# Weight slabs loaded as bf16 by GpSimd, folds moved beside other work, and the inverse of the softmax sums split in two

**Trace summary.** The page is one execution under the profiler, slowest core; times in us unless marked ns, Lnnn a source line. Parts: engine busy times, 40 slices in busy tenths (PEclk is TensorE's granted clock), DMA queues, the critical chain, the costliest instruction groups (busy, mean ns, idle before and its releaser), DMA issues.

```text
span 2182.0 us, 36746 instructions; the slowest of 8 cores (2170.2 to 2182.0 us)
## 1 busy us (share of the span) xinstructions
PE 1785.3 (82%) x13578; PEld 621.0 (28%) x13578; DVE 1169.1 (54%) x2038; ACT 1315.3 (60%) x985; POOL 332.0 (15%) x582
## 2 busy tenths in 40 slices
PE   3666878888887888888887888888887878888777
PEld 0222222323233232323233233332323223222222
DVE  5446555645546565646456654645555655643334
ACT  1233576767764466766774556676775456676772
POOL 0111221211112121111111221121111211010000
PEclk9778999999999899999999999999999989998999
DMA  7447121214123132313214122312314031111211
GB/s 227 129 156 222 35 68 54 69 64 126 49 76 95 54 87 78 93 54 107 78 54 116 54 78 83 97 54 76 110 44 126 35 78 61 42 40 40 78 39 68
DMA packets 65025, 179.62 MB, mean 82 GB/s; under 512 B 5970, under 2 KB 26706, under 8 KB 64852
## 3 DMA queue, kind: packets, MB, share of 16 engines
q1 hardware_dynamic: 47956, 160.50, 21.2%
q0 software_dynamic: 16896, 16.78, 5.1%
HBM read 126.92 MB, written 67.11 MB: 89 GB/s over the span
## 4 chain that ended last, share of the span: by engine, by line
PE 55%; ACT 18%; DVE 13%; issue 10%; DMA 2%; POOL 1%; SPq 0%; DVEq 0%; ACTq 0%; POOLq 0%
ACT PT L1045 16%; PE PS L584 9%; PE PS L654 8%; PE PS L637 8%; PE PS L561 8%; PE PS L680 5%; PE PS L628 5%; PE PS L617 4%; PE PS L685 3%; DVE bn L821 3%; DVE w_sb L877 2%; DVE ln_sb L839 2%; PE PS L626 1%; PE PS L573 1%; DMA x_sb<-ffnT 1%
## 5 line engine op out<-in xcount | busy, mean ns | idle before, releaser
L1045 ACT ACTIVATE PT<-PS,bexp 128x2048 bf16<-128x2048 f32 (+3 forms) x640 | 1094.3, 1710 | 612.7 <-PE PS L654 591.1
L654 PE MATMUL PS<-q_sb,k_sb 32*128 32x512 bf16 (+3 forms) x2560 | 239.2, 361 | 152.2 <-ACT PT L1045 151.1
L584 PE MATMUL PS<-lnT,wqk_w 128*128 128x512 bf16 x1024 | 276.8, 407 | 54.4 <-DVE wqk_w L954 15.7
L561 PE MATMUL PS<-me_w,xT_sb 128*128 128x512 bf16 x1024 | 277.7, 406 | 39.4 <-DVE x_sb L848 29.6
L637 PE MATMUL PS<-me_w,lnT 128*128 128x512 bf16 x1024 | 259.4, 384 | 13.4 <-DVE w_sb L877 5.9
L680 PE MATMUL PS<-PT,v_sb 128*32 128x512 bf16 (+3 forms) x2560 | 240.8, 366 | 18.5 <-DVE PT L924 15.3
L821 DVE BATCH_NORM_STATS2 bn<-x_sb 128x6 f32<-128x512 f32 x384 | 244.7, 679 | 3.3 <-DMA x_sb<-x 0.9
L685 PE MATMUL PS<-PT,consts_sb 128*32 128x512 bf16 (+3 forms) x2560 | 234.9, 356 | 0.0
L877 DVE SCALAR_TENSOR_TENSOR u_sb<-PS,bqk,cos_sb 128x512 bf16<-128x512 f32 x128 | 95.8, 748 | 212.4 <-PE PS L584 212.4
L503 POOL TENSOR_SCALAR vv<-mv 128x1 f32<-128x1 f32 x192 | 41.0, 214 | 985.8 <-DVE mv L824 984.9
L654 PEld LDWEIGHTS PS<-q_sb,k_sb 32*128 32x128 bf16 x2560 | 71.8, 91 | 417.3 <-issue 414.4
(11 more groups left out here) (87 smaller groups left out, 1551.8 us busy)
## 6 DMA issues: line engine op xcount, KB each, us to landing
x_sb<-x SPq DMA_DIRECT2D x64, 512.0 KB, 5.1
x_d<-x_sb SPq DMA_DIRECT2D x64, 512.0 KB, 2.9
x_sb<-x_d SPq DMA_DIRECT2D x64, 512.0 KB, 3.5
out<-x_sb SPq DMA_DIRECT2D x64, 512.0 KB, 2.7
xT_sb<-xT POOLq DMA_DIRECT2D x32, 512.0 KB, 9.8
x_sb<-w_attn SPq DMA_DIRECT2D x24, 512.0 KB, 4.9
x_sb<-ffnT SPq DMA_DIRECT2D x8, 512.0 KB, 17.9
x_sb<-cprojT SPq DMA_DIRECT2D x8, 512.0 KB, 7.7
```

The source lines that it names most:

```text
L561: mm = pe.matmul(bank(bk), xT3[:, d, 128 * j:128 * j + 128], me_w[:, 1024 * d + 512 * h:1024 * d + 512 * h + 512], start=(d == 0), stop=(d ...
L584: mm = pe.matmul(bank(bk), wqk_w[:, 1024 * d + 128 * m:1024 * d + 128 * m + 128], lnT2_3[:, d, :], start=(d == 0), stop=(d == 7))
L654: mm = pe.matmul(PS[:, 512 * r + off:512 * r + 512], k_sb[32 * r:32 * r + 32, 2048 * kt + T * g + 128 * (c % 4): 2048 * kt + T * g + 128 * ...
L1045: act.activation(PT4[:, e % 3, :, off:], PS3[:, 0:4, off:], AF.Exp, bias=bexp[:, b:b + 1]).then_inc(*K.up("act_done", ("exp", n, i)))
```

**Timings so far.**

| | before |
|---|---|
| measured, median of 3 | 2180.42 us |
| profiled execution, its time / span of its slowest core | 2183.53 / 2182.0 us |
| PE, DVE, ACT, POOL busy | 1785.3, 1169.1, 1315.3, 332.0 us |
| chain that ended last | PE 55%, ACT 18%, DVE 13%, issue 10% |
| granted TensorE clock, mean of the core | 0.947 |
| first L561 (F1) / first L584 (QK) matmul | 37.04 / 80.39 us |
| value projections of tile 0 (L617), wait ahead of them | 145.02 to 154.53 us, 5.75 us |
| first score matmul (L654) | 166.62 us |
| last x load of the chain lands, next DVE work on it | 176.38 us |
| casts of slabs, 16 on ACT (L1068) / 16 on DVE (L943) | 16.7 / 16.0 us busy |
| PE waiting for ACT's exponential (L654 <- L1045) | 151.1 us in 198 waits |
| ACT waiting for scores (L1045 <- L654) | 591.1 us |

**Reference program.**

```python
x = x + 0.5 * ffn(layernorm(x))                  # x: 32 x 2048 x 1024
x = x + attn(layernorm(x))
x = x + 0.5 * ffn(layernorm(x))

def ffn(x):                                      # R = 64
    return x @ weight.T + x.reshape(..., 16, 64).sum(-2) @ disha
def attn(x):                                     # 16 heads of 64, latent L = 32
    q, k, v = heads(x @ c_attn_w.T + c_attn_b)
    q, k, v = q @ q2l_w.T + q2l_b, k @ kv2l_w.T + kv2l_b, v @ kv2l_w.T + kv2l_b
    q, k = rope(q), rope(k)
    att = softmax(causal((q @ wqk_w.T + wqk_b) @ k.T * L ** -0.5))
    return heads_back(att @ v @ l2o_w.T + l2o_b) @ cproj_w.T + cproj_b
```

**Modification.** Nothing is cast by VectorE or ScalarE: GpSimd's DMAs write the slabs as bf16 into buffers that are not yet in use. SyncE therefore loads the x rows 4 and 5 right behind the first ones. Folds 0 to 7 (two slabs each, with one ScalarE eviction for both) stand behind the eight `F1` units of tile 0, folds 8 to 11 and the value projections between the `QK` units. The output's fold becomes ten units (`CF`, `CE`) among the fill of stage 1, beside the attention of tile 1, and takes its PSUM banks in turn with the other units. Ln stays where it was in ScalarE's order, its Exp comes one chunk later, and `ymul` with it. For later tiles `V` units 1 to 3 stand a little earlier. The first tile's xT load waits for the third block of the feed-forward's weight, the slabs for the sixth.

```diff
         o += [("T2", 2), ("ap2", 3), ("T2", 3)]
         for m in range(8):
-            o += [("fold", m), ("QK", m)] + ([("R", m - 1)] if m > 0 else [])
+            o += [("QK", m)] + ([("fold", 8 + (m - 1) // 2)] if m % 2 else []) + ([("R", m - 1)] if m > 0 else [])
             o += [("NQ",)] if m == 5 else []
-        o += [("fold", 8), ("R", 7), ("fold", 9), ("NK",), ("fold", 10), ("MB",), ("fold", 11)]
-        o += [("V", j) for j in range(4)] + [("fold", f) for f in range(12, 16)] + [("ceff",)]
+        o += [("V", 0), ("R", 7), ("V", 1), ("NK",), ("V", 2), ("MB",), ("V", 3)]
+        for m, k in enumerate([k for k in o if k[0] == "F1"]):
+            o.insert(o.index(k) + 1, ("fold", m))
     else:
-        o += [("V", 0), ("T2", 2), ("ap2", 3), ("T2", 3)]
+        o += [("V", 0), ("T2", 2), ("ap2", 3), ("V", 1), ("T2", 3)]
         o += [("QK", 0), ("QK", 1), ("R", 0), ("QK", 2), ("R", 1), ("QK", 3), ("R", 2), ("QK", 4), ("R", 3),
-              ("QK", 5), ("R", 4), ("NQ",), ("QK", 6), ("R", 5), ("QK", 7), ("R", 6), ("V", 1), ("R", 7), ("V", 2),
-              ("NK",), ("V", 3), ("MB",)]
+              ("QK", 5), ("R", 4), ("NQ",), ("QK", 6), ("R", 5), ("QK", 7), ("R", 6), ("V", 2), ("R", 7), ("V", 3),
+              ("NK",), ("MB",)]
...
+def _project():
+
+    return [("CF", 0, g, h) for g in range(4) for h in range(2)] + [("CE", 0, 0), ("CE", 0, 1)]
...
+    if s == (1 if nt >= 3 else 0):
+        behind = _project()
...
+            o.append(("rinv", s - 1, 3))
+        if c == (1 if nt >= 3 else 0) and s > 0:
             o.append(("ymul", s - 1, 3))
...
             if c % n == 1 and c > n:
+                o.append(("rinv", s, c // n - 1))
+            if c % n == 2 and c > n:
                 o.append(("ymul", s, c // n - 1))
...
+    def slab(k):
+
+        if k < 2:
+            return lnT3[:, 1024 * k:1024 * k + 1024]
+        if k < 6:
+            return PT[:, 1024 * (k - 2):1024 * (k - 2) + 1024]
+        if k < 12:
+            return y_sb[:, 1024 * (k - 6):1024 * (k - 6) + 1024]
+        if k < 14:
+            return q_sb[:, 2048 + 1024 * (k - 12):2048 + 1024 * (k - 12) + 1024]
+        if k < 16:
+            return sq_sb[:, 1024 * (k - 14):1024 * (k - 14) + 1024]
+        if k < 24:
+            kv, i = (k_sb, k - 16) if k < 20 else (v_sb, k - 20)
+            return kv[:, 2048 + 1024 * i:2048 + 1024 * i + 1024]
+        kv, i = (k_sb, k - 24) if k < 28 else (v_sb, k - 28)
+        return kv[:, 3 * 2048 + 1024 * i:3 * 2048 + 1024 * i + 1024]
...
-        def slab(k):
-            before = slab_use(k)
-            if before is not None:
-                K.wait_ge(sy, "sync", caster(before)[1], ("cast", before))
-            else:
-                K.wait_ge(sy, "sync", "dve_done", ("me", min(7, SLAB[k] - 3)))
-            src = d_wattn[128 * k:128 * k + 128, :] if k < 24 else d_cpT[128 * (k - 24):128 * (k - 24) + 128, :]
-            sy.dma_start(out=x_sb[:, 1024 * SLAB[k]:1024 * SLAB[k] + 1024], in_=src).then_inc(
-                *K.up("xin%d" % SLAB[k], ("slab", k), 16))
 
         sy.dma_start(out=disha[:, 0:1024], in_=d_disha2).then_inc(*K.up("disha_in", 0, 16))
         sy.dma_start(out=consts[:], in_=d_consts).then_inc(*K.up("const_in", 0, 16))
@@ -428,15 +436,11 @@
         load_rope(0)
         K.wait_ge(sy, "sync", "dve_done", ("me", 0))
         load_x(3)
-        for k in range(32):
-            slab(k)
-        K.wait_ge(sy, "sync", "dve_done", "smalls")
-        sy.dma_start(out=r_sb[0:1, :], in_=d_cpb[:, 0:512]).then_inc(*K.up("cpb_in", 0, 16))
-        sy.dma_start(out=yraw[0:1, :], in_=d_cpb[:, 512:1024]).then_inc(*K.up("cpb_in", 0, 16))
-        last = {SLAB[k]: k for k in range(32)}
         for i in range(4, min(NXA, NSUB)):
-            K.wait_ge(sy, "sync", caster(last[i])[1], ("cast", last[i]))
+            K.wait_ge(sy, "sync", "dve_done", ("me", i - 3))
             load_x(i)
+        K.wait_ge(sy, "sync", "pe_done", ("fold", 0))
+        sy.dma_start(out=cpb[0:1, 0:1024], in_=d_cpb).then_inc(*K.up("cpb_in", 0, 16))
...
+        def load_slab(k):
+            src = d_wattn[128 * k:128 * k + 128, :] if k < 24 else d_cpT[128 * (k - 24):128 * (k - 24) + 128, :]
+            pool.dma_start(out=slab(k), in_=src).then_inc(
+                *K.up("w_in%d" % (k // 2) if k < 24 else "cp_in", ("slab", k // 2), 16))
+
+        K.wait_ge(pool, "pool", "me_in2", 0)
         load_xT(0)
+        K.wait_ge(pool, "pool", "me_in5", 0)
+        for k in range(24):
+            load_slab(k)
         for k in plan:
             if k[0] in ("st1", "st2", "st3"):
                 rstd(*k)
+            elif k == ("fold", 0, 8):
+                for i in range(24, 32):
+                    load_slab(i)
...
+            bk = 2 + 2 * (f % 2)
+            K.wait_ge(pe, "pe", "w_in%d" % f, ("slab", f))
+            if f >= 2:
+                K.wait_ge(pe, "pe", "act_done", ("fold", f - 2))
+            else:
+                K.wait_ge(pe, "pe", "dve_done", "biases")
             for k in (2 * f, 2 * f + 1):
-                K.wait_ge(pe, "pe", caster(k)[1], ("cast", k))
-                if k < 24:
-                    bk = 2 + k % 2
-                    if k >= 2:
-                        K.wait_ge(pe, "pe", caster(k - 1)[1], ("fold", k - 2))
-                    else:
-                        K.wait_ge(pe, "pe", "dve_done", "biases")
-                    for c in range(8):
-                        mm = pe.matmul(PS[:, 512 * bk + 64 * c:512 * bk + 64 * c + 64],
-                                       wb[:, 1024 * (k % 4) + 128 * c:1024 * (k % 4) + 128 * c + 128],
-                                       bd_q if k < 8 else bd_kv, start=True, stop=True)
-                    mm.then_inc(*K.up("pe_done", ("fold", k)))
-                    continue
-                g, o = divmod(k - 24, 2)
-                for h in range(2):
-                    src = wb[:, 1024 * (k % 4) + 512 * h:1024 * (k % 4) + 512 * h + 512]
-                    bk = 2 * (g % 2) + h
-                    if o == 0 and g == 0:
-                        K.wait_ge(pe, "pe", "dve_done", ("me", 7))
-                    elif o == 0 and g == 1:
-                        K.wait_ge(pe, "pe", "dve_done", ("fold", 23))
-                        K.wait_ge(pe, "pe", "act_done", ("fold", 22))
-                    elif o == 0:
-                        K.wait_ge(pe, "pe", "dve_done", ("cpfold", g - 2, h))
-                    pe.matmul(PS[64 * o:64 * o + 64, 512 * bk:512 * bk + 512], bd_l2o, src,
-                              start=True, stop=True, tile_position=(0, 64 * o))
-                    mm = pe.matmul(PS[0:1, 512 * (4 + h):512 * (4 + h) + 512], l2ob8[:, k - 24:k - 23], src,
-                                   start=(k == 24), stop=False)
-                mm.then_inc(*K.up("pe_done", ("fold", k)))
-
-        def const_row():
-
+                for c in range(8):
+                    mm = pe.matmul(PS[:, 512 * (bk + k % 2) + 64 * c:512 * (bk + k % 2) + 64 * c + 64],
+                                   slab(k)[:, 128 * c:128 * c + 128], bd_q if k < 8 else bd_kv, start=True, stop=True)
+            mm.then_inc(*K.up("pe_done", ("fold", f)))
+
+        def fold_cp(n, g, h):
+
+            bk = start_unit(("CF", n, g, h))
+            K.wait_ge(pe, "pe", "cp_in", ("slab", 15))
+            for o in range(2):
+                mm = pe.matmul(PS[64 * o:64 * o + 64, 512 * bk:512 * bk + 512], bd_l2o,
+                               slab(24 + 2 * g + o)[:, 512 * h:512 * h + 512], start=True, stop=True,
+                               tile_position=(0, 64 * o))
+            mm.then_inc(*K.up("pe_done", ("CF", n, g, h)))
+
+        def const_row(n, h):
+
+            bk = start_unit(("CE", n, h))
+            row = PS[0:1, 512 * bk:512 * bk + 512]
+            for k in range(8):
+                pe.matmul(row, l2ob8[:, k:k + 1], slab(24 + k)[:, 512 * h:512 * h + 512], start=(k == 0), stop=False)
             for g in range(4):
-                for h in range(2):
-                    K.wait_ge(pe, "pe", "dve_done", ("cpfold", g, h))
-                    mm = pe.matmul(PS[0:1, 512 * (4 + h):512 * (4 + h) + 512], bv4[:, g:g + 1],
-                                   cp_w[:, 1024 * g + 512 * h:1024 * g + 512 * h + 512],
-                                   start=False, stop=(g == 3))
-            mm.then_inc(*K.up("pe_done", "ceff"))
+                K.wait_ge(pe, "pe", "dve_done", ("ev", "CF", n, g, h))
+                mm = pe.matmul(row, bv4[:, g:g + 1], cp_w[:, 1024 * g + 512 * h:1024 * g + 512 * h + 512],
+                               start=False, stop=(g == 3))
+            mm.then_inc(*K.up("pe_done", ("CE", n, h)))
...
+        def logarithm(n, g):
+            K.wait_ge(act, "act", "pe_done", ("PV", n, (g + 1) * nchunk(n) - 1))
+            K.wait_ge(act, "act", "dve_done", ("y", n, g - 1) if g else ("y", n - 1, 3) if n else "smalls")
+            act.activation(r_sb[:], bank(5), AF.Ln).then_inc(*K.up("act_done", ("ln", n, g)))
+
```

(120 more changed lines are left out.)

2 lines of the change are left out of this document (removed).

**Forecast.** The prediction took the kernel, where the change acts, to be bound by a serial start-up. Its terms: 2180 - 50 (start) + 7 (output's fold in stage 1) - 8 (split inverse) = 2129 us, range 2108 to 2152.

**Effect.** The kernel now needs 3.2% less time.

The changed kernel takes 2110.39 us (median of 4 runs, 2106.26 to 2116.9), against 2181.22 us for the kernel before in the same comparison. The ratio is 0.9678, 95% interval 0.9652 to 0.9704. The forecast was 2129 us.

A forecast was written before the change was run, and what follows sets the result against it.

The forecast's parts named there:

- The start: Before the attention: projections without casts or folds between them, useful work starting near 122 instead of 176 us; -50 us.
- The folds beside the feed-forward: Start: folds set among the first feed-forward's matmuls give back about 4 us, counted within the -50.
- The wait for the x rows: After the first scores: second tile's x rows no longer queue behind the slabs, a load holding the chain for 8.66 us.
- The output's fold in stage 1: Stage 1: 40 matmuls at 0.22 us and about 9 us of VectorE, partly hidden; +7 us.
- The split of Ln and Exp: Attention: each half fits a gap where ScalarE waits for scores; 64 times 0.48 us, perhaps a quarter counting; -8 us.
- The way to a slower end that was named: GpSimd's 24 DMA issues delay reciprocal deviations, casting transfers starve x and folds; about 2190 us; chance of slower 0.03.

**Why the prediction was right in direction and 19 us too high.**

The main cause of the 71 us is the shorter start: the first exponential of the attention moved from 164.3 to 121.5 us (mean of eight cores), -42.8 us of -71.4. The second is that stages 2 to 15 ran 34.8 us shorter: the same matmuls kept TensorE busy 25.8 us less, at a mean granted clock of 0.977 instead of 0.961, and its waits fell by 8.7. Stage 1 gave back 8.8. The prediction was 2129 us (start -50, stage 1 +7, split of Ln and Exp -8), and 2110.39 was measured.

- **The start, forecast at -50: nearly right.** The forecast was that without casts and with the folds elsewhere the eight query and key projections follow each other by projection and rotation alone, that the output's fold leaves the start, and that the wait for x goes. First exponential and stage 0 together gave -45.4. With the loading alone changed (slabs written as bf16 by GpSimd, nothing cast by VectorE or ScalarE, tile 0's value projections between its other units, every later stage's plan as before) the first exponential came at 142.0 us: 22.3 of the 42.8 us. All of that lies ahead of the value projections: the first query projection came 7.6 us earlier, and from it to the first value projection it was 47.7 instead of 63.7 us. With only the output's fold put back into the start it came 12.6 us later than after, and with only the other folds put back between the projections 6.7 us later; of this last figure a part is one fold's 5.66 us wait for its slab. 22.3 + 12.6 + 6.7 is 41.6, so the parts nearly add up. The projections, forecast 3.7 us apart at the full clock, were 3.55 us apart; from the first of them to the first value projection it was 29.3 us, and 30 to 42 had been forecast for the eight. The Trainium skill, page "DMA: Bandwidth & Descriptors", section "SWDGE vs HWDGE vs iDMA", ties a cast within a DMA to transfers that GpSimd issues; the trace agrees in so far as the casting loads of this kernel are all GpSimd's, and GpSimd issued the 24 of the projections' weights from 19.3 to 32.1 us, about 0.5 us each. They did not hold up its other work: it took up the first subtile's variance at 39.78 us, 0.18 us after VectorE had it.
- **The folds beside the feed-forward, forecast to give back 4 us by TensorE's work there: right in sign, by another mechanism.** They wait 13.9 us for slabs there. The last pass over the feed-forward's weight began 6.7 us earlier than before (28.95 for 35.67 us), and the first projection still began at 80.52 us (80.39 before).
- **The wait for the x rows, counted at 8.66 us: a misread piece of the chain.** VectorE had waited 0.85 us for them in the kernel before; beside the transfer it computed the output's constant row (from 166.86 us) and three subtiles' statistics (from 170.52 us). The statistics stand in the same place after the change, 121.08 to 127.78 us, and only the constant row is gone from there. From the first exponential to the last of these statistics it was 10.8 us before (167.18 to 177.98) and 6.9 after (120.86 to 127.78), and stage 0 as a whole gained 2.6 us. Without this term the forecast for the start was -41 us, and -42.8 was measured; the term itself should have been 3 to 4 instead of 9.
- **The output's fold in stage 1, forecast +7: right.** Stage 1 grew by 8.8 us, and fell by 9.1 when the fold was put back. Since it costs 12.6 us in the start and 2.3 in stage 0, its move is worth 6 to 8 us net (mean span 2108.8 to 2112.4 us with it back, 2103.1 to 2107.0 after).
- **The split of Ln and Exp, forecast at -8: mis-sized, the largest miss.** The term took 0.48 us for each of 64 groups and held only a quarter of them to be paced by ScalarE, which gave 8 us. With the split alone in the kernel before, stages 2 to 15 took 21.7 us less (whole kernel 2157.98 us, ratio 0.9853); with only the split undone after, 15.4 us more (2128.74 us). Per group it is nearer to 0.27 us (6.05 to 5.78 us over two chunks, in the kernel before with the split added), but groups of all stages give it: 9.25 to 9.03 us over the two chunks in the stages with short rows of chunks. An estimate from both, 32 groups at 0.27 and 24 at 0.22, is 14 of the 21.7 us. In the changed kernel the same intervals differ by less (5.86 to 5.78 and 9.38 to 9.16), which makes 8 of the 15.4. So the intervals explain half to two thirds. By TensorE's account the split took 6.3 us from its waits and 15.0 from its busy time, at a clock of 0.972 instead of 0.961 (in the changed kernel 5.5 and 8.9, 0.977 instead of 0.972): the larger part came as clock, which the prediction had no term for. That TensorE was busy for 82% of the time did not mean that ScalarE's delays were free; the scores have one set of PSUM banks, so scores and exponential of successive chunks alternate in every stage.
- **The new place of the value projections, not priced: worth 6 to 9 us.** Put back alone they cost 6.3 us in stages 2 to 15. Without the split two kernels that differ in this and in the start are 8.8 us apart (1786.1 against 1777.3). The edit takes away TensorE's waits for the last subtile's normalized rows (12.1 us in a window of 1000 us before, not among the longest after) and brings as many others: the sum of waits is 260.9 us either way. The gain lies in busy time (1499.2 to 1492.6 us), at a clock of 0.977 instead of 0.974.
- **The granted clock, not priced: inside the last two terms, and about 10 us by itself.** With the plan of every stage from 0 on as before and only the start changed, stages 2 to 15 still took 10.6 us less, at a mean clock of 0.968 instead of 0.961; 7.5 of them are TensorE's busy time and 2.8 its waits. The same stage took 118.50 us at 0.91 and 113.80 us at 0.97, with equal work. The levels are 1.2 and 2.4 GHz. That the same sequence of work was granted more of the full level after a shorter start is measured; why, is open, and no run was made for it. The 34.8 us are these 10.6 and 24.2 (1786.1 to 1761.9) for the split and the value projections, with the folds' places in them, which make at most 1.3 us there.

The way to a slower end that was named, GpSimd's issues making the reciprocal deviations late and its transfers starving the loads, did not happen. The DMA engines were busy (DMA share 0.98 over the start), and TensorE waited 13.9 us for slabs and 7.7 us for the late xT, but the start as a whole was 43 us shorter.

**What to carry to other kernels.**

When weights are prepared on the chip, let the DMA cast and write them into buffers that are idle in the start; that took casts and slot waits out of the serial chain and was half of the start's gain (22.3 of 42.8 us). Price a small operation in the gap of an alternating pair (scores, exponential) at every occurrence, not by the busy share of either engine. When an edit is worth more or less than its waits say, compare TensorE's busy time and granted clock over the same matmuls: here they held 25.8 of the 34.8 us that the steady stages gained. And before counting a removed wait as gain, look at what the waiting engine still has to do there.

**What was not expected of the hardware.**

Equal plans ran at different granted clocks. After a start of 142 instead of 164 us, stages 2 to 15 had a mean of 0.968 instead of 0.961 and took 10.6 us less; the cores of one kernel lie up to 5.7 us apart there before and 8.1 in this one. Only one execution of each was read by stages, but the four of the kernel with the shorter start agree (mean spans 2136.7 to 2139.2 us). So differences of under half a per cent between kernels of this kind, in stages that an edit doesn't touch, may be the clock's.
